# Query and key projections copied raw to SBUF, softplus in wider pieces, keys ahead of queries

### Which function is being tuned?

```python
xn = _layernorm(x, axis=-1)
x = x + attn(xn) + ffn(xn)

def attn(x):                       # S 2048, 16 heads of 64
    q, k, v = x @ wq.T, x @ wk.T, x @ wv.T          # split in heads
    q_mag, k_mag = softplus(q), softplus(k)
    q_embed = stack([q_mag * cos(qp), q_mag * sin(qp)])   # 128 per head
    k_embed = stack([k_mag * cos(kp), k_mag * sin(kp)])
    scores = einsum('bhsd,bhtd->bhst', q_embed, k_embed) / D ** 0.5
    return (softmax(scores) @ v) @ wo.T

def ffn(x):                        # three cycles of a coupling MLP and a twist
    gf = _global_net(x.mean(axis=1))
    for _ in range(3):
        tf = _coupling_net(out, ...)
        out = out + coupling(gf, tf) * _twist(out)
```

### What was edited?

For pairs 1 to 7 of each sequence VectorE copies each projected unit from PSUM to SBUF as float32 (`qcp`). ScalarE then takes the exponential over K as a whole (2,048 columns, in place) and over Q in halves of 1,024, and the logarithm of the same pieces one block later at the earliest. The two steps and the ropes are put in by block number (1, 2, 5 and 8 blocks after the last copy), K is projected ahead of Q, and Q's second half is finished in the first blocks of the next pair. Pair 0 keeps its old form. Two `mag` buffers become one of 2,048 columns, and `V1` moves within its region.

```diff
+    def raw_unit(s, j, w, ch):
+        return [("qk", s, j, w, ch, c) for c in range(CK)] + [("qcp", s, j, w, ch)]
...
+        later = []
+        def soft(st, n):
+            if st[0] == "qcp":
+                _, s, j, w, ch = st
+                if ch == NCH - 1 or w == 0 and ch % 2:
+                    part = ch // 2 if w == 0 else 0
+                    later.append((n + 1, ("sexp", s, j, w, part)))
+                    later.append((n + 2, ("sln", s, j, w, part)))
+                    for half in (range(2) if w else (part,)):
+                        later.append((n + 5 + 3 * half * w, ("rope", s, j, w, half)))
...
-                    fills += qk_unit(s, j + 1, u // 4, u % 4)
+                    fills += raw_unit(s, j + 1, 1 - u // 4, u % 4)
...
+                for st in [st for t, st in later if t <= n and (st[0] != "rope" or 1 <= i % 16 < 14)]:
+                    o.add(*st)
+                    later[:] = [e for e in later if e[1] != st]
...
-    V = [R("V0", "v0", 0, TB * VW, BF16), R("V1", "v1", 0, TB * VW, BF16)]
+    V = [R("V0", "v0", 0, TB * VW, BF16), R("V1", "v1", 24 * K - 2 * TB * VW, TB * VW, BF16)]
+    raw = [R("rawq", "ex", 0, S, F32), R("rawk", "v0", 2 * TB * VW, S, F32)]
-    mag = [R(f"mag{i}", "tab", (16 + 2 * i) * K, 1024, BF16) for i in range(2)]
+    mag = R("mag", "tab", 16 * K, S, BF16)
...
+    def read_before(s, j, w, part):
+        if w == 0:
+            return [(s, j, 1, part)]
+        return [(s, j - 1, u, h) for u in range(2) for h in range(2)]
...
+            elif kind == "sexp":
+                s, j, w, part = key
+                c0, c1 = (0, S) if w else (part * 1024, part * 1024 + 1024)
+                for ch in range(c0 // 512, c1 // 512):
+                    b, k = at("qk", s, j, w, ch, 0)
+                    act.wait_ge(sem[f"{b}_free"], k)
+                act.activation(raw[w][:, c0:c1], raw[w][:, c0:c1], AF.Exp, bias=0.0, scale=1.0).then_inc(sem["sexp_done"], 1)
+            elif kind == "sln":
+                s, j, w, part = key
+                c0, c1 = (0, S) if w else (part * 1024, part * 1024 + 1024)
+                act.wait_ge(sem["sexp_done"], nth("sexp", *key))
+                act.wait_ge(sem["rope_done"], max(nth("rope", *r) for r in read_before(s, j, w, part)))
+                act.activation(mag[:, c0:c1], raw[w][:, c0:c1], AF.Ln, bias=1.0, scale=1.0).then_inc(sem["sln_done"], 1)
...
+            elif kind == "qcp":
+                s, j, w, ch = key
+                bank, n = at("qk", s, j, w, ch, 0)
+                v.wait_ge(sem[f"{bank}_full"], n)
+                if j > 1 or s and j:
+                    v.wait_ge(sem["sln_done"], nth("sln", *((s, j - 1) if j > 1 else (s - 1, NP - 1)), w, 0 if w else ch // 2))
+                v.tensor_copy(raw[w][:, ch * 512:(ch + 1) * 512], pw(bank)[:]).then_inc(sem[f"{bank}_free"], 1)
             elif kind == "rope":
-                v.wait_ge(sem["ln1p_done"], nth("ln1p", s, j, w, 2 * half + 1))
+                if j:
+                    v.wait_ge(sem["sln_done"], nth("sln", s, j, w, 0 if w else half))
+                else:
+                    v.wait_ge(sem["ln1p_done"], nth("ln1p", s, j, w, 2 * half + 1))
```

More of the change, by code:

```diff
@@ L148, in attention @@
             mm = [k for k, st in enumerate(fills) if st[0] in ("qk", "v")]
-            total, given, pos, held = len(mm), 0, 0, []
+            total, given, pos = len(mm), 0, 0
             for i in range(64):
@@ L158, in attention @@
                     turn_then_put(fills[pos])
+                    soft(fills[pos], n)
                     pos += 1
@@ L174, in attention @@
                         given += 1
[L176 to L179, removed]
+                    turn_then_put(fills[pos])
+                    soft(fills[pos], n)
                     pos += 1
[L181 to L184, removed]
+            assert pos == len(fills)
         for n in (NP * 64 - 2, NP * 64 - 1):
@@ L489, in build_program @@
              "w0_full w0_free w1_full w1_free s0_full s0_free s1_full s1_free pv0_full pv0_free pv1_full pv1_free "
-             "score_full exp_done pv_done qexp_done ln1p_done rope_done ktab_done ones_done "
+             "sexp_done sln_done score_full exp_done pv_done qexp_done ln1p_done rope_done ktab_done ones_done "
              "eps_set ang_done trig_a trig_done bst_done mv_done rln_done rs_done lnorm_done "
@@ L758, in act_program @@
                 half = nth("rope", s, j, w, ch // 2)
-                if half > 2:
-                    act.wait_ge(sem["rope_done"], half - 2)
+                before = max(half - 2, min(nth("rope", s, 0, w, 0) for w in range(2)) - 1)
+                if before:
+                    act.wait_ge(sem["rope_done"], before)
                 e, to = nth(kind, *key) % 2 * 512, ch % 2 * 512
-                act.activation(mag[half % 2][:, to:to + 512], etmp[:, e:e + 512], AF.Ln, bias=1.0, scale=1.0).then_inc(sem["ln1p_done"], 1)
+                act.activation(mag[:, half % 2 * 1024 + to:half % 2 * 1024 + to + 512], etmp[:, e:e + 512], AF.Ln, bias=1.0, scale=1.0).then_inc(sem["ln1p_done"], 1)
             elif kind == "score":
@@ L933, in dve_program @@
                 c0 = half * 1024
+                m0 = (half if j else n % 2) * 1024
                 for hh in range(2):
                     lo = hh * 64
-                    v.tensor_mul(dst[hh][0:64, c0:c0 + 1024], mag[n % 2][lo:lo + 64, :], cs_[lo:lo + 64, c0:c0 + 1024])
-                    op = v.tensor_mul(dst[hh][64:128, c0:c0 + 1024], mag[n % 2][lo:lo + 64, :], sn_[lo:lo + 64, c0:c0 + 1024])
+                    v.tensor_mul(dst[hh][0:64, c0:c0 + 1024], mag[lo:lo + 64, m0:m0 + 1024], cs_[lo:lo + 64, c0:c0 + 1024])
+                    op = v.tensor_mul(dst[hh][64:128, c0:c0 + 1024], mag[lo:lo + 64, m0:m0 + 1024], sn_[lo:lo + 64, c0:c0 + 1024])
                 op.then_inc(sem["rope_done"], 1)
@@ L1146, in pool_program @@
                 (s,) = key
-                b, n = at("qk", s, NP - 1, 1, NCH - 1, 0)
-                pool.wait_ge(sem[f"{b}_full"], n)
+                for w in range(2):
+                    b, n = at("qk", s, NP - 1, w, NCH - 1, 0)
+                    pool.wait_ge(sem[f"{b}_full"], n)
                 pool.dma_start(w1t[:], w1_d).then_inc(sem["w1_ld"], 16)
@@ L1151, in pool_program @@
                 (s,) = key
-                pool.wait_ge(sem["rope_done"], nth("rope", s, NP - 1, 1, 1))
+                pool.wait_ge(sem["rope_done"], nth("rope", s, NP - 1, 0, 1))
                 pool.dma_start(w2t[:], w2_d).then_inc(sem["w2_ld"], 16)
```

### Where does the old version spend its time?

One profiled execution on the slowest core, in us unless ns is written; L12 is line 12 of the kernel. 1 busy time (PEld: TensorE's weight loads), 2 busy tenths in 40 slices (PEclk: granted clock), 3 DMA queues, 4 the chain that ended last, 5 costly groups with the idle time before them and its releaser, 6 DMA issues.

```text
span 1959.7 us, 41796 instructions; the slowest of 8 cores (1949.7 to 1959.7 us)
## 1 busy us (share of the span) xinstructions
PE 1740.6 (89%) x15156; PEld 919.4 (47%) x15156; DVE 761.6 (39%) x1381; ACT 1506.8 (77%) x1936; POOL 18.9 (1%) x38
## 2 busy tenths in 40 slices
PE   5898899988888998999799989999898889899995
PEld 3455555545445544444345545555445464344442
DVE  6534543343321024545562254333232201335454
ACT  5698899999999645655458989999999975554643
POOL 0000000000000000000000000000000000000000
PEclk9999999999999899999899999999999989999998
DMA  8300011111007001222521000000000340011112
GB/s 245 60 3 11 13 34 34 44 34 44 2 2 152 33 22 44 77 97 76 140 97 34 12 2 12 12 2 12 12 2 2 68 85 23 1 37 61 64 66 97
DMA packets 21794, 91.46 MB, mean 47 GB/s; under 512 B 2656, under 2 KB 2912, under 8 KB 20064
## 3 DMA queue, kind: packets, MB, share of 16 engines
q1 hardware_dynamic: 17280, 65.07, 10.1%
q0 software_dynamic: 4320, 23.73, 7.2%
HBM read 95.73 MB, written 16.78 MB: 57 GB/s over the span
## 4 chain that ended last, share of the span: by engine, by line
PE 53%; ACT 25%; issue 10%; DVE 9%; DMA 2%; ACTq 1%; DVEq 0%; SPq 0%
ACT pt L773 17%; PE ps_s L557 15%; PE ps_w L652 8%; PE ps_w L539 7%; PE ps_pv L576 6%; PE ps_w L637 6%; PE ps_w L525 4%; PE ps_s L694 3%; ACT mag L762 2%; PE ps_w L664 2%; ACT etmp L752 1%; PE ps_w L604 1%; DMA lx<-x 1%; DVE yt L1089 1%; PE ps_w L593 1%
## 5 line engine op out<-in xcount | busy, mean ns | idle before, releaser
L773 ACT ACTIVATE pt<-ps_s 128x1024 bf16<-128x1024 f32 x1024 | 1002.6, 1026 | 71.2 <-PE ps_s L557 57.0
L557 PE MATMUL ps_s<-qe,ke 128*128 128x512 bf16 x2048 | 615.0, 382 | 88.5 <-ACT pt L773 75.9
L576 PEld LDWEIGHTS ps_pv<-V,pt 128*128 128x128 bf16 x8192 | 387.3, 98 | 264.8 <-issue 30.3
L576 PE MATMUL ps_pv<-V,pt 128*128 128x65 bf16 x8192 | 419.7, 194 | 13.0 <-DVE att L956 10.7
L539 PE MATMUL ps_w<-xn,wqk 128*128 128x512 bf16 x1024 | 320.9, 381 | 6.7 <-ACT etmp L752 3.7
L557 PEld LDWEIGHTS ps_s<-qe,ke 128*128 128x128 bf16 x2048 | 155.3, 97 | 252.6 <-issue 200.7
L812 ACT ACTIVATE h<-ps_w,sm 128x512 bf16<-128x512 f32 x144 | 99.0, 689 | 172.1 <-PE ps_w L652 94.9
L637 PE MATMUL ps_w<-xn,w1t 128*128 128x512 bf16 x768 | 181.6, 379 | 11.6 <-ACT ub L797 8.2
L936 DVE TENSOR_TENSOR ke<-mag,TcK 64x1024 bf16<-64x1024 bf16 x64 | 43.9, 685 | 268.5 <-ACT mag L762 267.9
L525 PE MATMUL ps_w<-wvt,xn 128*128 128x512 bf16 x512 | 142.5, 385 | 1.2 <-ACT V L744 1.0
L694 PE MATMUL ps_s<-woT,ai 128*128 128x512 bf16 x512 | 120.7, 387 | 16.0 <-DVE yt L1098 16.0
(11 more groups left out here) (131 smaller groups left out, 1346.5 us busy)
## 6 DMA issues: line engine op xcount, KB each, us to landing
ut<-x SPq DMA_DIRECT2D x32, 512.0 KB, 3.6
xt<-x SPq DMA_DIRECT2D x32, 512.0 KB, 3.7
out<-yt SPq DMA_DIRECT2D x32, 512.0 KB, 3.4
lx<-x SPq DMA_DIRECT2D x16, 512.0 KB, 7.8
wqk<-wqk POOLq DMA_DIRECT2D x16, 512.0 KB, 6.0
wvt<-wv POOLq DMA_DIRECT2D x4, 1024.0 KB, 11.1
w1t<-cnw POOLq DMA_DIRECT2D x2, 2048.0 KB, 20.6
gw<-gcw SPq DMA_DIRECT2D x2, 2048.0 KB, 22.8
```

Source lines behind the costliest of these rows:

```text
L557: mm = pe.matmul(ps_s[blk % 2][:, m * 512:(m + 1) * 512], ke[j % 2][hh][:, blk * 128:(blk + 1) * 128], qe[j % 2][hh][:, q0:q0 + 512], star ...
L576: mm = pe.matmul(ps_pv[m][:, t * (D + 1):(t + 1) * (D + 1)], pt[(n - 1) % 3][:, (4 * m + t) * 128:(4 * m + t + 1) * 128], V[j // 4][:, at_ ...
L773: act.activation(pt[(n - 1) % 3][:], ps_s[blk % 2][:], AF.Exp, bias=-8.0, scale=0.125).then_inc(sem["exp_done"], 1)
```

### What were the times without the change?

| | |
|---|---|
| median of 3 runs | 1962.05 us (1961.73 to 2144.19) |
| profiled execution, its time | 1961.3 us |
| its span, slowest core | 1959.7 us (cores 1949.7 to 1959.7) |
| PE busy | 1740.6 us (89%) |
| ACT busy | 1506.8 us (77%) |
| DVE busy | 761.6 us (39%) |
| L773 score exponentials, x1024 | 1002.6 us, mean 1026 ns |
| L752 exp of the projections, x128 | 76.1 us, mean 595 ns |
| L762 ln of the projections, x128 | 81.3 us, mean 635 ns |
| L936 rope multiplies into ke, x64 | 43.9 us, mean 685 ns |

### What was predicted before the run?

The prediction took ScalarE to set the pace of the attention stage, in lockstep with TensorE. From 1962 us it took 10 us for less ScalarE work and 3 us for the pair boundary: 1949, stated as 1950 us, range 1934 to 1966.

### Did it help?

Run time went up by 2.0%.

The changed kernel is slower: ratio 1.0204, interval 1.0189 to 1.022. Its undisturbed executions took 2000.94, 2001.55 and 2001.86 us beside 1961.73, 1962.05 and 1964.64 us before; three executions of each kernel, in which the cores of a die ran at a lower clock, are left out. The prediction was 1950 us, in 1934 to 1966.

A forecast was written before the change was run, and what follows sets the result against it.

The forecast's parts named there:

- ScalarE sets the pace of the attention stage, and work that leaves it shortens the stage: Attention stage: softplus work leaving ScalarE saves nearly its own length, 8.0 to 7.3 us a pair, 10 us over 14 pairs.
- A gain at the pair boundary: Between pairs: K's last rotation no longer precedes the next scores, Q's late half can wait 16 blocks; 0.2 us a pair.
- The eight added VectorE copies ... fit an engine that sat idle for 63.0 us of 210: VectorE in the attention stage: eight copies of about 0.6 us each fit its idle time before K's rotations.
- The named way to the other side: K's two long ScalarE instructions, 3.5 us, starve TensorE: 1.5 us more a pair over eight pairs, 1975 us; no separate chance.

### Why was the prediction wrong?

The main cause of the 2.0% loss is that the new VectorE copies hold a PSUM bank while they queue on VectorE. A pair of heads has 64 blocks of attention, and the projections of the next pair are put among them as fills. In pairs 4 to 6, at block 50, a copy stood behind four rope multiplies (2.8 us); TensorE needed its bank for the next unit of the projections, stood for 2.62 us, and ScalarE idled 4.16 us before the exponential of block 51, and up to 5.5 us where TensorE's granted clock fell meanwhile. With only the ropes put a few blocks later, behind that copy, the kernel came from 1.0204 to 1.0102 times the time before: 20 us of the loss of 40.

- **ScalarE sets the pace of the attention stage, and work that leaves it shortens the stage: right, and its size too.** Forecast were 0.7 us a pair, 10 us in all. The two attention stages, one for each sequence, became 40.2 us longer while ScalarE's idle time in them, before all its instructions, grew by 48.9 us (73.8 to 122.7, mean of the cores), so 8.7 us of work did leave it. With the exponentials of the projections taken on ScalarE out of PSUM, no copies, and the wide logarithms, the new order and Q's late half kept, the kernel took 1946.56 us, ratio 0.9915.
- **A gain at the pair boundary, because K's last rotation no longer precedes the next pair's scores, forecast 3 us: not shown.** TensorE's waits for that rotation (2.5 us on the slowest core before) are gone, but ScalarE's idle time before the first four exponentials of pairs 1 to 7 rose from 5.8 to 13.0 us (mean of the cores). The first 16 blocks of pairs 4 to 6 did become shorter, 17.3 us for 18.1, but so did those of pair 0 (16.4 for 17.7), which no boundary precedes. No run tried this alone.
- **"The eight added VectorE copies ... fit an engine that sat idle for 63.0 us of 210": the step that failed.** The idle share of an engine says nothing of when a given instruction is served. The copy took over from ScalarE's exponential the duty of freeing the bank, so its delay in the queue, and not its 0.69 us, went onto the path. With VectorE's order left alone and only the transposes of the attention output moved, so that the next unit took the other bank, the ratio fell from 1.0204 to 1.0030, 34 us. The same move in the kernel before gave 0.9946, so some 10 of those 34 us have nothing to do with the copies.
- **The named way to the other side, that K's two long ScalarE instructions (an exponential and a logarithm over 2,048 columns) starve TensorE, 12 us and 1975 us in all: a real cost, but a second one.** With K's exponential and logarithm in halves the kernel took 1988.1 us, 15 us of the loss. The prediction looked for this cost in the first four pairs; the halves gave back 4.0 us of ScalarE's idle time there and 10.6 in pairs 4 to 6. Part of it was not foreseen: TensorE waits 1.57 and 1.66 us around the long pieces, and in some pairs its granted clock is then 0.57 over the next 4 us, with four fills at 1.91 us for 1.02. The prediction put a loss, if one came, down to the long pieces alone, and gave an outcome slower by over 2% a chance of 0.04.

Not divided further: of the 52.5 us of new idle time before the score exponentials (70.1 to 122.6), 34.5 lie before the exponential of block 51 and 6.4 before those of blocks 3, 19 and 35, behind TensorE's other bursts of fills (the last of them, in late pairs, also behind K's pieces); about 12 lie elsewhere, half of them before those of blocks 1 and 6. The causes overlap, and their single gains (20 and 15 us) need not add.

### What carries over to other kernels?

When the instruction that frees a shared buffer is moved to another engine, cost it by what stands ahead of it in that engine's program at that moment, not by the engine's idle share; then see which instruction of the producer needs the buffer next. A late copy costs nothing where the next unit has another bank. Small pieces on the pacing engine are worth something beside their length: they fill its own gaps and keep the other engine's waits short. Here an exponential and a logarithm of 2,048 columns, one block apart, cost 15 us more than halves of them, while with the exponentials left in pieces of 512 columns the wide logarithms came at no loss (ratio 0.9915).

### What did the runs show that was not expected?

- In the changed kernel TensorE waits 1.6 us for ScalarE twice, around K's two long instructions. In pair 6 of the slowest core its granted clock fell behind them (0.57 over 568 to 572 us), and ScalarE idled 1.98 us before the exponential of block 35; in pair 5, with waits of 1.58 and 1.67 us and TensorE busy for 2.75 of 6 us, the clock stayed at 1.00 and it idled 0.51. The same waits thus cost 0.5 or 2 us.
- Pair 1 became faster in the changed kernel: 160.9 us for both sequences before, 152.6 after (mean of the cores). Before, VectorE's reductions of 2.3 us stood with the ropes ahead of the VectorE copy that frees the bank of the values' projection, and ScalarE idled 4.3 us before the exponential of block 19; after, 0.75. The new order took that collision away and made the one at block 50; no run tried this alone.
- The later place of the attention output's transposes is worth 0.5% by itself in the kernel before (ratio 0.9946).
